# An eight-core transformer block: split projections read the high and low halves of x together, and the FFN's normalisation is divided into a centring and a scale at the end

## The edit

The high and low parts of x stand side by side in one tile `x2`, so that a projection takes the high weights times both in one matmul of 512 columns, with the two halves of its PSUM bank as results, and the low weights times high x in one of 256. ScalarE copies the second half out of PSUM (`partial`), VectorE adds it to the first (`both_parts`), and `rotate` and `cosine_part` read the sum from SBUF. Ahead of the FFN the rows are only centred; their mean comes from sums that the residual addition accumulates. The variance is taken later, from squares that ScalarE sums, and its inverse root multiplies the FFN's result at the very end. VectorE takes the two low splits and the additions of the bias that GpSimd had. The first projection of group 1 goes ahead of the first scores. Transposes ahead of the FFN go by half a row and are interleaved with other matmuls, and there are 7 split slots.

```diff
-NRAW, NSPLIT = 6, 5
+NRAW, NSPLIT = 6, 7
+BIAS_AT = 40
...
-POOL_LOW = (FFN_CHUNK + 1, FFN_CHUNK + 3)
...
+    part2, total = sb("part2", [P, 2, TOK]), sb("total", [P, 2, TOK])
...
-    wh, wl = sb("wh", [P, NSPLIT, D], F32R), sb("wl", [P, NSPLIT, D], F32R)
-    xh, xl = sb("xh", [P, A8, TOK], F32R), sb("xl", [P, A8, TOK], F32R)
+    high = [(sb(f"wh{i}", [P, D], F32R), sb(f"wl{i}", [P, D], F32R)) for i in range(EARLY_SPLITS)]
+    wh, wl = zip(*(high + low_slots))
+    x2 = sb("x2", [P, A8, 2, TOK], F32R)
+    xh, xl = x2[:, :, 0], x2[:, :, 1]
...
                 nxt = (step + 1) * JQ
+                if step == 0:
+                    sine_part(nxt)
                 normalise(2 * step)
                 if step < NKV - 1:
-                    sine_part(nxt)
+                    sine_part(nxt + (step == 0))
                 normalise(2 * step + 1)
                 if step < NKV - 1:
-                    for j in range(1, JQ):
+                    for j in range(1 + (step == 0), JQ):
                         sine_part(nxt + j)
...
-            for i in POOL_LOW:
-
-                pool.wait_ge(w_hi, i + 1)
-                g.tensor_tensor(wl[:, i % NSPLIT, :], raw[:, i % NRAW, :], wh[:, i % NSPLIT, :].bitcast(F32),
-                                ALU.subtract).then_inc(pool_lo, 1)
-            for b in range(BPC):
-
-                pool.wait_ge(bias_in, 16)
-                pool.wait_ge(xn_ready, 2 * b + 2)
-                g.tensor_tensor(h[:, b, :], h[:, b, :], bias[:], ALU.add).then_inc(hb_ready, 1)
...
-                    last = three(proj_ps[:, m % 2, 0:TOK], wh[:, slot, w], wl[:, slot, w],
-                                 xh[:, a, :], xl[:, a, :], a == 0, a == A8 - 1)
+                    for both in ((True, False) if a == 0 else (False, True)):
+                        if both:
+                            last = mm(proj_ps[:, m % 2, :], wh[slot][:, w], x2[:, a].rearrange("q i s -> q (i s)"),
+                                      start=(a == 0), stop=(a == A8 - 1))
+                        else:
+                            mm(proj_ps[:, m % 2, 0:TOK], wl[slot][:, w], xh[:, a, :], start=False, stop=False)
...
+            project(JQ)
+            scores(0)
+            project(JQ + 1)
+            scores(1)
+            project(JQ + 2)
+            turn_probs(0)
+            project(JQ + 3)
+            attend(0)
+            project(JQ + 4)
+            turn_probs(1)
+            wo_units(0, [(0, 0), (1, 0)])
+            attend(1)
+            wo_units(0, [(2, 0), (0, 1), (1, 1), (2, 1), (3, 0), (3, 1)])
+
+            for step in range(1, NKV):
...
-            wo_units(NKV - 1, [(hq, 1) for hq in range(GQ - 1)])
-            turn_x(2)
-            wo_units(NKV - 1, [(GQ - 1, 1)])
-            token_major(ffn_chunk, 2, None, (1, 2))
+            wo_units(NKV - 1, [(hq, 1) for hq in range(GQ - 2)])
+            turn_x(0, 0)
+            wo_units(NKV - 1, [(hq, 1) for hq in range(GQ - 2, GQ)])
+            token_major(ffn_chunk, 1, None, {(0, 5): (1, 0), (1, 2): (0, 1), (1, 4): (1, 1)})
...
+            def squares(b):
+
+                act.wait_ge(xn_ready, 2 * b + 2)
+                spare = prob[:].rearrange("q u h s -> q (u h s)") if b == 0 else qT[:, 0].rearrange("q h s -> q (h s)")
+                nc.scalar.activation(spare, xn[:, b, :], ACT.Square,
+                                     accum_out=square_sum[:, b:b + 1]).then_inc(squared, 1)
...
-            def rotate(m):
+            def partial(m):
                 act.wait_ge(chunk_used, kq_chunk(m // JQ) + m % JQ + 1)
                 if m >= 2:
+                    act.wait_ge(proj_free, m - 1)
+                copy(part2[:, m % 2, :], proj_ps[:, m % 2, TOK:], part_ready)
+
+            def rotate(m):
+                act.wait_ge(proj_free, m + 1)
+                if m >= 2:
                     act.wait_ge(rope_done, m - 1)
-                ps = proj_ps[:, m % 2, 0:TOK]
-                nc.scalar.activation(rot[0:64, m % 2, :], ps[64:128, :], ACT.Copy)
-                nc.scalar.activation(rot[64:128, m % 2, :], ps[0:64, :], ACT.Copy).then_inc(rot_ready, 1)
+                x = total[:, m % 2, :]
+                nc.scalar.activation(rot[0:64, m % 2, :], x[64:128, :], ACT.Copy)
+                nc.scalar.activation(rot[64:128, m % 2, :], x[0:64, :], ACT.Copy).then_inc(rot_ready, 1)
...
-            load_sqrt()
-            while n_split < FFN_CHUNK + 2:
-                split()
-            deviation(2)
             split()
             split()
-            x_high(2)
+            x_high(0, 0)
             split()
+            split()
+            x_high(1, 0)
+            split()
+            x_high(0, 1)
+            x_high(1, 1)
+            squares(0)
+            squares(1)
+            deviation(2)
             deviation(3)
-            x_high(3)
...
+            def centre(b):
+
+                dve.wait_ge(h_added, HALVES * (b + 1))
+                v.tensor_scalar(mean2[:, b:b + 1], h_sum[:, b, 0:1], h_sum[:, b, 1:2], 1.0 / D,
+                                ALU.add, ALU.mult).then_inc(mean_ready, 1)
+                dve.wait_ge(mean_ready, b + 1)
                 for i in range(2):
                     x = slice(i * BANK, (i + 1) * BANK)
-                    v.tensor_scalar(xn[:, b, x], h[:, b, x], mv[:, b, 0:1], r,
-                                    ALU.subtract, ALU.mult).then_inc(xn_ready, 1)
-
-            def x_low(n):
-                for i in range(2):
-                    dve.wait_ge(x_hi, 2 * (n - BPC) + i + 1)
-                    low(x_slice(xl, n, i), blocks(turned_bank(n, i)), x_slice(xh, n, i), x_lo)
+                    v.tensor_scalar(xn[:, b, x], h[:, b, x], mean2[:, b:b + 1], None, ALU.subtract).then_inc(xn_ready, 1)
+
+            def variance(b):
+                dve.wait_ge(squared, b + 1)
+                v.tensor_scalar(rstd[:, b:b + 1], square_sum[:, b:b + 1], 1.0 / D, EPS,
+                                ALU.mult, ALU.add).then_inc(var_ready, 1)
+
+            def x_low(b, i):
+                dve.wait_ge(x_hi, turn_order(b, i))
+                low(x_slice(xl, b, i), blocks(turned_bank(b, i)), x_slice(xh, b, i), x_lo)
+
+            def add_bias(b):
+                dve.wait_ge(bias_in, 16)
+                dve.wait_ge(xn_ready, 2 * b + 2)
+                v.tensor_tensor(h[:, b, :], h[:, b, :], bias[:], ALU.add).then_inc(hb_ready, 1)
...
+            def both_parts(m):
+                dve.wait_ge(part_ready, m + 1)
+                if m >= 2:
+                    dve.wait_ge(rot_ready, m - 1)
+                v.tensor_tensor(total[:, m % 2, :], proj_ps[:, m % 2, 0:TOK], part2[:, m % 2, :],
+                                ALU.add).then_inc(proj_free, 1)
+
             def cosine_part(m):
-
-                dve.wait_ge(rot_ready, m + 1)
-                v.tensor_tensor(seqs(direct[:, m % 2, :]), seqs(proj_ps[:, m % 2, 0:TOK]), cosr[:],
-                                ALU.mult).then_inc(proj_free, 1)
+                dve.wait_ge(proj_free, m + 1)
+                v.tensor_tensor(seqs(direct[:, m % 2, :]), seqs(total[:, m % 2, :]), cosr[:], ALU.mult).then_inc(cos_done, 1)
 
             def roped(m):
                 g, j = group_head(m)
-                dve.wait_ge(proj_free, m + 1)
+                dve.wait_ge(cos_done, m + 1)
...
-                    v.tensor_tensor(x, x, acc[:, b, half, :], ALU.add).then_inc(h_added, 1)
+                    v.scalar_tensor_tensor(x, x, 1.0, acc[:, b, half, :], ALU.mult, ALU.add,
+                                           accum_out=h_sum[:, b, half:half + 1]).then_inc(h_added, 1)
...
-                v.tensor_tensor(x, x, acc[:, b].rearrange("q z o -> q (z o)")[:, cols], ALU.add).then_inc(res_ready, 1)
+                v.scalar_tensor_tensor(x, acc[:, b].rearrange("q z o -> q (z o)")[:, cols], rstd[:, b:b + 1], x,
+                                       ALU.mult, ALU.add).then_inc(res_ready, 1)
...
+                if step == 0:
+                    both_parts(nxt)
+                    cosine_part(nxt)
+                    maxima(u)
+                    split()
+                    roped(nxt)
+                    inverse(u)
+                    both_parts(nxt + 1)
+                    cosine_part(nxt + 1)
+                    maxima(u + 1)
+                    roped(nxt + 1)
+                    split()
+                    inverse(u + 1)
+                    probs_low(u)
+                    both_parts(nxt + 2)
+                    cosine_part(nxt + 2)
+                    roped(nxt + 2)
+                    both_parts(nxt + 3)
+                    attn_low(u)
+                    split()
+                    cosine_part(nxt + 3)
+                    roped(nxt + 3)
+                    split()
+                    both_parts(nxt + 4)
+                    probs_low(u + 1)
+                    cosine_part(nxt + 4)
+                    split()
+                    attn_low(u + 1)
+                    roped(nxt + 4)
+                    for _ in range(GQ - 1):
```

(103 more changed lines are left out.)

111 lines of the change are left out of this document (50 added, 61 removed).

## The computation

```python
h = s4d_rows(...)                                  # (16, 128, 1024), the front part
h = h + attention(layernorm(h), wq, wk, wv, wo)    # 32 query heads, 8 key heads, size 128
h = h + ffn(layernorm(h), W, bias, A, Bf, coeffs, scales)

def layernorm(x, eps=1e-5):
    m, v = mean(x), var(x)
    return (x - m) / sqrt(v + eps)

q = x @ wq.T; k = x @ wk.T; v = x @ wv.T           # D = 1024
q = q * cos + rotate_half(q) * sin                 # the same for k
probs = softmax(q @ k.T / sqrt(128) + causal)
out = (probs @ v) @ wo.T
ffn: x @ W.T + bias + sum_e (x @ A_e.T) @ Bf_e.T * coeffs_e * scales_e
```

## The kernel as it stood

| | |
|---|---|
| time, median of 3 runs | 360.49 us (360.41 to 377.78) |
| profiled execution | 359.05 us; its span 357.3 us |
| TensorE matmul busy | 339.0 us, 95% of the span |
| VectorE, ScalarE, GpSimd busy | 71%, 58%, 19% |
| share of TensorE in the chain that ended last | 86% |
| `rotate`, each of two ScalarE copies of 64x256 from PSUM | 381 ns, x40 |
| `cosine_part` on VectorE, 128x256 from PSUM | 424 ns, x40 |
| VectorE idle before a group's first mask addition, until the scores | 34.7 us in all |
| VectorE low split of a chunk, 128x1024 | 1247 ns, x86 |

### Profiler output for the unedited kernel

One profiled execution on the slowest core, in us unless ns is written; L12 is line 12 of the kernel. 1 busy time (PEld: TensorE's weight loads), 2 busy tenths in 40 slices (PEclk: granted clock), 3 DMA queues, 4 the chain that ended last, 5 costly groups with the idle time before them and its releaser, 6 DMA issues.

```text
span 357.3 us, 6657 instructions; the slowest of 8 cores (355.4 to 357.3 us)
## 1 busy us (share of the span) xinstructions
PE 339.0 (95%) x2636; PEld 302.1 (85%) x2636; DVE 253.4 (71%) x400; ACT 207.9 (58%) x389; POOL 67.1 (19%) x82
## 2 busy tenths in 40 slices
PE   6787899999899999999999999999999999969996
PEld 6655688789898899899899899989989987758984
DVE  6999988557688378478658837837856868995623
ACT  3976743356778187367638728727755847733510
POOL 1600000002241032023013105103301412172000
PEclk9999999999999999999999999999999999989999
DMA  6950367945436735825653553573474425852103
GB/s 157 307 156 2 76 141 207 309 156 172 139 125 180 212 120 163 231 83 165 189 172 122 175 179 120 173 235 104 147 215 131 139 98 174 224 161 87 61 0 117
DMA packets 20543, 54.71 MB, mean 153 GB/s; under 512 B 6176, under 2 KB 7712, under 8 KB 20384
## 3 DMA queue, kind: packets, MB, share of 16 engines
q1 hardware_dynamic: 20512, 54.28, 50.2%
HBM read 51.13 MB, written 2.10 MB: 149 GB/s over the span
## 4 chain that ended last, share of the span: by engine, by line
PE 86%; DVE 10%; issue 1%; ACT 1%; DMA 1%; POOL 0%; DVEq 0%
PE acc L864 13%; PE acc L866 12%; PE acc L865 12%; PE proj L866 11%; PE proj L864 11%; PE proj L865 11%; PE score L970 4%; DVE lt L391 2%; PE pair L669 2%; PE turn L979 2%; PE res L655 2%; PE turn L864 1%; PE turn L866 1%; PE turn L865 1%; DVE wl L1191 1%
## 5 line engine op out<-in xcount | busy, mean ns | idle before, releaser
L1191 DVE TENSOR_TENSOR wl<-raw,wh 128x1024 fp32r<-128x1024 f32 x86 | 106.0, 1247 | 19.8 <-ACT wh L1055 18.9
L1055 ACT ACTIVATE wh<-raw 128x1024 fp32r<-128x1024 f32 x88 | 91.5, 1056 | 30.5 <-PE acc L866 27.7
L864 PE MATMUL proj<-xh,wh 128*128 128x256 f32 x336 | 97.2, 289 | 0.0
L866 PE MATMUL proj<-xh,wl 128*128 128x256 f32 x336 | 95.0, 283 | 0.0
L865 PE MATMUL proj<-xl,wh 128*128 128x256 f32 x336 | 94.9, 283 | 0.0
L865 PEld LDWEIGHTS proj<-xl,wh 128*128 128x128 f32 x336 | 64.3, 191 | 0.4
L864 PEld LDWEIGHTS proj<-xh,wh 128*128 128x128 f32 x336 | 64.3, 191 | 0.4
L866 PEld LDWEIGHTS proj<-xh,wl 128*128 128x128 f32 x336 | 64.2, 191 | 0.0
L1101 ACT ACTIVATE prob<-prob,stat 128x128 f32<-128x128 f32 x64 | 24.9, 391 | 54.0 <-DVE stat L1273 54.0
L827 POOL TENSOR_TENSOR rot<-rot,sinr 128x256 f32<-128x256 f32 x40 | 32.4, 810 | 114.2 <-ACT rot L1095 114.0
L864 PE MATMUL acc<-wh,oh 128*128 128x512 f32 x128 | 50.4, 394 | 0.0
(11 more groups left out here) (190 smaller groups left out, 489.4 us busy)
## 6 DMA issues: line engine op xcount, KB each, us to landing
raw<-in_stream SPq DMA_DIRECT2D x92, 512.0 KB, 5.0
qsc<-qsc SPq DMA_DIRECT2D x4, 256.0 KB, 4.1
h_rows<-hx SPq DMA_DIRECT2D x4, 256.0 KB, 3.5
h<-h_rows SPq DMA_DIRECT2D x4, 256.0 KB, 4.2
out<-h SPq DMA_DIRECT2D x3, 256.0 KB, 2.6
bias<-in_bias SPq DMA_DIRECT2D x1, 512.0 KB, 4.2
steps<-in_steps SPq DMA_DIRECT2D x1, 384.0 KB, 4.8
out<-h SPq DMA_DIRECT2D x2, 128.0 KB, 1.9
```

What stands on the lines that cost most here:

```text
L864: mm(out, wah, bh, start=start, stop=False)
L866: return mm(out, wal, bh, start=False, stop=stop)
L1055: nc.scalar.activation(dst, src, ACT.Copy).then_inc(done, 1)
L1191: v.tensor_tensor(dst, src, hi.bitcast(F32), ALU.subtract).then_inc(done, 1)
```

## Expected

TensorE was taken to bound the kernel by its matmul time and three waits: 360.5 - 4.3 (projections) - 6.4 (waits and lower clock) + 2.8 (new group waits) = 352.6 us; predicted 352.5 us, range 348.5 to 358.5 us.

## Measured

The edit cost 4.6% of the run time.

| | before | changed |
|---|---|---|
| median of all runs, first measurement | 368.6 us (360.41 to 377.78) | 377.59 us (376.23 to 384.13) |
| ratio | | 1.046, interval 1.041 to 1.050 |
| median of all runs, second measurement | 360.49 us (359.12 to 378.15) | 377.32 us (376.2 to 377.5) |
| ratio there | | 1.048, interval 1.044 to 1.051 |
| profiled execution; its span | 359.05; 357.3 us | 376.23; 374.4 us |

By these ratios the change makes the kernel 4.6% to 4.8% slower; the medians of all runs of the first measurement lie 2.4% apart. The ratios set runs of the kernel before in which all cores had the full clock against runs of the changed kernel in which cores of both dies had a lower one; other runs of the kernel before had it as well, and took up to 378 us.

A forecast was written before the change was run, and what follows sets the result against it.

The forecast's parts named there:

- the 8 us that it priced: Behind TensorE's two waits ahead of the FFN: clock at 0.79 over 8 us, worth 1.7 us of work, should go.
- The projections: TensorE's 40 projections of 8 blocks: a block costs 0.347 us after 0.360, only fixed matmul cost goes, saving 4.3 us.
- The first scores: TensorE's 1.5 us wait for the first rotated queries goes, with a projection ahead of the scores.
- The FFN stage: Ahead of the FFN: waits of 1.3 us (normalised rows) and 1.9 us (low parts) go, with 1.7 us of lower clock.
- The new wait in the groups: VectorE's queue from first scores to output weights grows 16.6 to 18.7 us: 0.4 us on seven groups, 2.8 us.
- The rival of the forecast: Copy and addition delay bank release on 35 in-group projections: 28 us more, about 378 us; slower by over 2% had 0.05.

## Review

### Why the prediction was wrong

The forecast was 352.5 us, faster; measured was 377.6 us, 4.6% slower. Two things went wrong: the clock, 12 us, and the price of the copy and the addition beside the new order, which makes the kernel slower by 5 us even at full clock.

**The main cause is TensorE's granted clock.** With the change it falls to 0.81 for about 162 us in every run, on some or all of the four core pairs (0-1, 2-3, 4-5, 6-7), and the slowest core sets the time. In two measurements no run of the changed kernel was without a fallen pair (18 of 20 and 18 of 24 pairs), while the kernel before had 4 of 44 beside the second of them, on the same chip. A core at full clock takes about 362.5 us with the change, one that falls about 374.5 us: 12 us. The step of the prediction that failed is its silent first one: that the sum could be worked out at the clock of the profile before, 1.0 outside the 8 us that it priced. The fall lay in no row of that profile, but the times beside it held it: one run in three took 377.78 us, a second level 4.8% above the others. The forecast should have read it as a risk, and asked whether the change touches the stretch where the fall begins.

The fall comes at 58 to 62.5 us, before any packed projection has run, and with all projections put back to three matmuls it came on 10 of 16 pairs. So the packing is not what brings it. Two other things that the change does raise the odds, though the diff above shows neither in full. It lets the weight stream go on before the rows of h are in, from 51.5 us in place of 55.9 us: with that wait alone taken out of the kernel before, the fallen pairs rose from 8 of 28 to 21 of 36. And in the v stage (the product with the weights of v, which begins at 53.7 us) it splits weight chunks earlier and in another order: with the old order and lead put back in the changed kernel 3 of 20 pairs fell, where two kernels with the new ones had 19 of 36 on the same chip. With both put back the fallen pairs went from 18 to 8 of 24. The wait alone put back was no cure, with 13 of 24 fallen on a chip where the kernel before had 8 of 28. Through what the two act no run shows. More traffic and more splitting as TensorE begins the v stage would be the obvious reading, but within one execution a core with 299 GB/s there kept the full clock while one with 180 GB/s fell.

The Trainium skill, TensorE: Matmul & The Clock Gate, "Seeing it yourself", tells of a peak-current limiter that takes a whole die to 13/16 of the clock once a third core of that die runs dense matmuls, and holds it while the load lasts. The level agrees with the 0.81 of the traces. The rest does not: here single pairs of cores fell while the other pair of the same die kept the full clock, and the clock came back at 221 us with TensorE still 98% busy (119.2 of 122 us). The measurement decides.

**At full clock the change still loses 5 us.** With the order of the v stage put back, and in runs without a fallen pair, the changed kernel took 365 to 366 us, which is outside the forecast range too. The forecast sum of -7.9 us can be checked term by term, on a core of that kernel at full clock (362.1 us against 357.3):

- The projections, forecast -4.3 us. The pace of a block was read rightly, 0.35 us after 0.36, but a whole projection went only from 2.96 to 2.91 us, which would be 40 x 0.05 = 2 us. In whole groups of five projections the packed matmuls gave even less, 0.1 us a group.
- The first scores, forecast -1.5 us. That wait fell from 1.5 to 0.4 us, and others came: with a projection ahead of the scores, TensorE waits 1.1 us for the low part of the first probabilities and 0.4 and 1.0 us for the low parts of the first output weights (3.4 us at once in the changed kernel with three matmuls put back). These are 2.9 us in place of 1.5, and up to group 1 the kernel is 2.3 us later, not 1.5 us earlier. Where the rest of that is lost was not shown.
- The FFN stage, forecast -4.9 us with the clock behind the waits. Right in mechanism: TensorE has no wait there, the clock stays at 1.0, and the stage from the last group's scores on takes 3.4 us less.
- The new wait in the groups, forecast +0.4 us each. The mechanism was named, but sized at less than half: beside a gain of 0.1 us from the matmuls, the copy and the addition cost 0.8 us a group and the new order 0.3 us, so that a group takes 30.35 in place of 29.33 us. The queue was added up as busy time. What costs is that low parts which TensorE waits for stand behind an addition, a cosine and a chunk split: it waits 3.7 us for those of the probabilities and 1.4 us for those of the attention, where with three matmuls put back it waits 0.7 us and not at all.

The rival of the forecast, that TensorE waits for copy and addition on each of 35 projections (about 378 us), gave nearly the measured time for a wrong reason: with the packing alone put into the kernel before, and its old order, the kernel took 395.0 us, 35 us more. But there too TensorE waits in the main for a low part, 2.4 to 2.5 us in most groups, and not for the bank of each projection, and the full change avoids most of it. That the number came out near the measured one is chance.

### What to carry to other kernels

When the times of a kernel have two levels, find where the clock falls in the slower one and treat that stretch as touched by any change to what is loaded or split there: here a fall is worth 17 us in the kernel before and 12 us in the changed one, where the forecast gain was 7.9. Fewer, wider matmuls of the same number of columns save only their fixed cost (0.05 us in 3 us), and a partial result to be added elsewhere costs more than that as soon as an engine off the path has its queue full while TensorE waits on it. Read the cost of an added operation from what stands behind it in the queue, not from the engine's busy share.

### What the runs showed of the hardware that was not expected

- The granted clock has a third level, 0.81. In all traced cores that fell it began 58 to 62.5 us into the span and ended at 220.5 to 222.5 us, early and late falls alike, with TensorE busy for 142.6 us or more of the 146 from 64 to 210 us; in all runs both cores of a pair fell together.
- In the second measurement a core that fell took 373.6 to 376.4 us with either kernel, though at full clock they differ by 5 us. A few took longer in other runs, up to 382.3 us in the first measurement of the changed kernel at a mean clock of 0.892; of these there is no trace.
- The odds differ by chip: the kernel before had 0 of 28, 8 of 28 and 4 of 44 fallen pairs on three chips. A comparison of such counts needs both kernels on one chip.
- VectorE's cosine multiplication of 128x256 takes 510 ns in the mean with both operands in SBUF, where it took 424 ns with one in PSUM (416 to 427 ns in all 40). The row of the changed kernel's page (busy us, mean ns, idle before):

```profile
L1305 DVE TENSOR_TENSOR direct<-total,cosr 128x256 f32<-128x256 f32 x40 | 20.4, 510 | 0.9
```

The mean hides two kinds. 32 of the 40 took 0.41 to 0.43 us, as before, and eight took 0.85 to 0.95 us, each time while GpSimd ran a multiplication. The addition, which reads one operand from PSUM, took 0.42 us beside the same one of GpSimd, which here runs from 134.21 us for 1.04 us:

```profile
134.22 0.42 DVE L1300 TENSOR_TENSOR total<-proj,part 128x256 f32<-128x256 f32 x1
134.68 0.85 DVE L1305 TENSOR_TENSOR direct<-total,cosr 128x256 f32<-128x256 f32 x1
```
